# A graph network on one core: TensorE and ScalarE empty their pipeline at the end of each piece in layer L2

## The chip, the cores and the metric

The kernel runs on one core of one Trainium2 chip. The metric is the device time of one execution in microseconds (us). Five engines work in parallel, each through its own instruction list: TensorE (PE, with its weight loads as PEld), VectorE (DVE), ScalarE (ACT), GpSimd (POOL) and SyncE (SP). They meet at semaphores. Here POOL issues all indirect (gather and scatter) transfers and SP the plain ones.

## The reference

Four graph layers run one after the other over 12500 nodes with 32 features and 200000 edges; each starts from `h = relu(layernorm(x))` and adds its result to `x`. The layer in question is L2:

```python
def _mlp(h, W1, b1, W2, b2):
    return relu(relu(h @ W1 + b1) @ W2 + b2)
past, future = edge_index                       # src, dst
fwd_in = concat([h[future], h[past], edge_attr], axis=1)      # 200000 x 80
fwd_agg = segment_sum(_mlp(fwd_in, W1f, b1f, W2f, b2f), future)
bwd_in = concat([h[past], h[future], edge_attr], axis=1)
bwd_agg = segment_sum(_mlp(bwd_in, W1b, b1b, W2b, b2b), past)
x = x + _mlp(concat([fwd_agg, bwd_agg], axis=1), W1n, b1n, W2n, b2n)
```

## The kernel before

**Order of the work.** The layers follow one another in scopes. L0 first ranks the edges; then every layer takes the edges, padded to 128 x 1568 and sorted by destination, in PC = 28 pieces of CW = 56 columns. A column is 128 edges, and one indirect transfer moves one column.

**L2's edge pass** (lines 1179 to 1336) is the place of the change. For piece i, with u = i % 2 choosing one of two buffers each of `comb`, `starts`, `onward` and `message`:

- SP (L1208, L1211, L1215) loads `starts` and the edge attributes of the piece and stores the sums of piece i-2.
- POOL first issues the 56 gathers of piece i into `comb` (L1231), and only then, in the same turn of its loop, the 56 scatters of piece i-1 from `message` to `flow` (L1239). Ahead of the gathers stands a wait for piece i-2 to be transposed (`s_turned`); ahead of the scatters stand two waits: `s_out2` at i*14, which is that ScalarE has written every message of piece i-1, and `s_ids`, that VectorE has put in the edge names.
- VectorE expands the destination rows with 32 scans (L675, called at L1258), copies the names into `message` once the scatter of piece i-2 has landed (L1264, L1265), and then, when all messages of piece i-1 are there, makes the running sums with 32 more scans and copies the last column to `tail` (L1271).
- TensorE and ScalarE handle a piece in PG = 14 groups of GC = 4 columns, GT = 392 groups in all. One group t has three stages. T: four transposes of `comb` (L1312), read out by ScalarE as `feat` (L1281). H: the first layer's product (L1319), read out as `hid` (L1287). O: the bias and the second layer's products (L1326, L1329), read out as `onward` and `message` (L1297, L1298).

Both engines run a software pipeline that is written out in program order. Step t does T(t), H(t-1), O(t-2), and the steps run without a break over all 392 groups:

```python
for t in range(GT + 2):
    if t < GT:          # T(t); at t % PG == 0 TensorE waits for s_far2, the piece's gathers
    h = t - 1           # H(t-1)
    o = t - 2           # O(t-2)
```

So at the first group of piece i, t = 14i, TensorE waits for the gathers of piece i (L1310) with H(14i-1), O(14i-2) and O(14i-1), the last work of piece i-1, still behind it in its list.

Of the kernel before, what the change touches and what calls it, by code (L numbers as in the profile page):

```python
# [32 lines left out]
PC = NC // CW  # L33
# [6 lines left out]
def gnn_kernel(nc, x, src, dst, edge_attr, W0, b0, Wq, Wk, Wv, Wo, W1f, b1f, W2f, b2f, W1b, b1b, W2b, b2b,  # L40
               W1n, b1n, W2n, b2n, w3, fc_w, fc_b, bias3, out):
    ctx = ExitStack()
    with ctx:
        used = {}

        def unique(name):
            used[name] = used.get(name, 0) + 1
            return name if used[name] == 1 else f"{name}_{used[name]}"

        def sb(name, shape, dt, c=ctx):  # L50
            return c.enter_context(nc.sbuf_tensor(unique(name), shape, dt))
# [95 lines left out]
        with Scope() as c:  # L147
# [5 lines left out]
            with nc.Block() as block:  # L153
                @block.gpsimd
                def _(pool):
                    pool.iota(ioi[:, :], pattern=[[1, P]], base=0, channel_multiplier=0).then_inc(s_iota, 1)
                    pool.iota(iopi[:, :], pattern=[[0, 1]], base=0, channel_multiplier=1).then_inc(s_iota, 1)
# [1021 lines left out]
        with Scope() as c:  # L1179
            normalise("norm2", c)  # L1180
            FW = 2 * D + DE
            PG = CW // GC
            GT = PC * PG
            comb = [sb(f"comb{u}", [P, CW, FW], F32, c) for u in range(2)]
            starts = [sb(f"starts{u}", [P, CW, D], F32, c) for u in range(2)]
            onward = [sb(f"onward{u}", [P, CW, D], F32, c) for u in range(2)]
# [11 lines left out]
            with nc.Block() as block:  # L1198
# [74 lines left out]

                @block.scalar
                def _(act):
                    for t in range(GT + 2):
                        if t < GT:
                            if t >= 2:
                                act.wait_ge(s_hidden, t - 1)
                            act.wait_ge(s_turned, t + 1)  # L1280
                            act.activation(feat[t % 2][:, :], psum[t % 2][0:FW, :], ACT.Copy).then_inc(s_feat, 1)  # L1281
                        h = t - 1
                        if 0 <= h < GT:
                            if h >= 2:
                                act.wait_ge(s_msg, h - 1)
                            act.wait_ge(s_hidden, h + 1)
                            act.activation(hid[h % 2][:, :], psum[2 + h % 2][:, :], ACT.Relu, bias=b1c[:, 0:1]).then_inc(s_rect, 1)  # L1287
                        o = t - 2
                        if 0 <= o < GT:
                            i, u = o // PG, o // PG % 2  # L1290
                            at = slice(o % PG * GC, (o % PG + 1) * GC)
                            if o % PG == 0 and i >= 2:
                                act.wait_ge(s_kept2[u], i // 2 * 16)
                                act.wait_ge(s_flow[u], i // 2 * (16 * CW))
                            act.wait_ge(s_msg, o + 1)
                            both = psum[4 + o % 2][:, 0:GC * 2 * D].rearrange("p (c w) -> p c w", c=GC)
                            act.activation(onward[u][:, at, :], both[:, :, 0:D], ACT.Relu)  # L1297
                            act.activation(message[u][:, at, 0:D], both[:, :, D:2 * D], ACT.Relu).then_inc(s_out2, 1)  # L1298

                @block.tensor  # L1300
                def _(pe):
                    for t in range(GT + 2):
                        if t < GT:
                            i, u = t // PG, t // PG % 2
                            if t % PG == 0:
                                pe.wait_ge(s_attr2[u], (i // 2 + 1) * 16)
                                pe.wait_ge(s_expanded, i + 1)
                                pe.wait_ge(s_far2[u], (i // 2 + 1) * (16 * CW))
                            if t >= 2:
                                pe.wait_ge(s_feat, t - 1)  # L1310
                            for j in range(GC):
                                ins = pe.transpose(psum[t % 2][0:FW, j * P:(j + 1) * P], comb[u][:, t % PG * GC + j, :], ident[:, :])  # L1312
                            ins.then_inc(s_turned, 1)
                        h = t - 1
                        if 0 <= h < GT:
                            pe.wait_ge(s_feat, h + 1)
                            if h >= 2:
                                pe.wait_ge(s_rect, h - 1)
                            pe.matmul(psum[2 + h % 2][:, :], wflow[:, :], feat[h % 2][:, :], start=True, stop=True).then_inc(s_hidden, 1)  # L1319
                        o = t - 2  # L1320
                        if 0 <= o < GT:
                            pe.wait_ge(s_rect, o + 1)
                            if o >= 2:
                                pe.wait_ge(s_out2, o - 1)
                            bank = psum[4 + o % 2]
                            pe.matmul(bank[:, 0:GC * 2 * D], ones[0:1, :], b2r[:, :, :, :].rearrange("a c k w -> a (c k w)"), start=True, stop=False,  # L1326
                                      skip_group_check=True)
                            for j in range(GC):
                                ins = pe.matmul(bank[:, j * 2 * D:(j + 1) * 2 * D], hid[o % 2][:, j * P:(j + 1) * P], w2[:, :], start=False,  # L1329
                                                stop=True, skip_group_check=True)  # L1330
                            ins.then_inc(s_msg, 1)
# [189 lines left out]
```

## Time and profile before

| | us |
|---|---|
| median of 3 runs | 14674.05 |
| lowest and highest | 14668.87, 14679.53 |
| the profiled execution, its own time | 14668.93 |
| its span in the trace | 14667.1 |
| POOL busy in the span | 9939.5 (68%) |
| DVE, PE, ACT busy | 5828.2, 4849.5, 2294.5 |
| L2's edge pass, from its first gather to its last scatter | 7455.87 to 11764.67 |

The profiled execution is one of the program's executions and stands 5.1 us below the median. Busy counts only the instructions themselves; a wait or the time between two issues shows as idle time ahead of the next instruction, with what ended it. All positions are in us from the start of the span. "L" and a number is a line of the kernel, except in "L0" to "L3", which are the four layers.

### The profile page before, as it was taken

How to read it: one execution, taken by the hardware profiler on the slowest of the kernel's cores; microseconds unless marked ns; L12 is line 12 of the kernel's file. 1: busy time of each engine (PE TensorE's matmuls, PEld its weight loads, DVE VectorE, ACT ScalarE, POOL GpSimd, SP SyncE). 2: the span in 40 equal slices, each digit the busy share in tenths (PEclk: the TensorE clock that was granted, in tenths of full speed). 3: DMA queues.
4: the chain of work that ended last, by engine and by line, in shares of the span. 5: the costliest groups of instructions: out<-in, count | busy, mean ns of one | idle time of the engine just before them, and what ended most of it. 6: DMA issues, size and time to landing. Idle time of an engine off the chain costs nothing. (4 is left out here: it accounts for less than half of the span.)

```text
span 14667.1 us, 94505 instructions
## 1 busy us (share of the span) xinstructions
PE 4849.5 (33%) x26613; PEld 3291.4 (22%) x26940; DVE 5828.2 (40%) x17287; ACT 2294.5 (16%) x6585; POOL 9939.5 (68%) x10211
## 2 busy tenths in 40 slices
PE   3565555056554200000034545545545401000002
PEld 2444444044443100000012323323323200000002
DVE  7976666166666133333200101001001061565562
ACT  0233333044443000000011111111111100000000
POOL 0377777777777577777576676776766645777773
PEclk9877777577887555555555555555555555555555
DMA  0122222211221122222111111111111143222221
GB/s 12 33 60 47 51 47 51 71 54 54 57 58 45 28 53 55 54 54 54 30 34 25 30 27 30 27 25 30 27 25 30 21 153 13 70 72 78 70 70 47
DMA packets 902045, 685.63 MB, mean 47 GB/s; under 512 B 670168, under 2 KB 827992, under 8 KB 894360
## 3 DMA queue, kind: packets, MB, share of 16 engines
q1 hardware_dynamic: 571952, 487.83, 11.5%
q0 software_dynamic: 326560, 191.43, 7.9%
q8 instruction: 223, 3.65, 0.1%
q14 instruction: 294, 2.41, 0.1%
q10 hardware_dynamic: 3016, 0.31, 0.0%
HBM read 373.74 MB, written 305.14 MB: 46 GB/s over the span
## 5 line engine op out<-in xcount | busy, mean ns | idle before, releaser
L571 POOL DMA_INDIRECT rec<-slot,place x1568 | 1673.2, 1067 | 1032.5 <-DMA slot<-in_edge_attr_dram 554.8
L1239 POOL DMA_INDIRECT flow<-message,turn x1568 | 1502.7, 958 | 848.0 <-issue 470.2
L823 POOL DMA_INDIRECT got<-table,far x1568 | 1539.2, 982 | 495.9 <-issue 477.6
L964 POOL DMA_INDIRECT l1got<-table,far x1568 | 1498.0, 955 | 500.6 <-issue 500.6
L964 POOL DMA_INDIRECT l3got<-table,far x1568 | 1481.0, 944 | 499.7 <-issue 499.7
L1231 POOL DMA_INDIRECT comb<-table,far x1568 | 1480.6, 944 | 477.9 <-issue 477.9
L1054 PE MATMUL banks<-fix_diag,ones 128*128 128x512 f32 x4 | 4.1, 1141 | 4316.0 <-DVE fix_diag L1078 4316.0
L1312 PE MATMUL banks<-ident,comb 128*80 128x128 f32 x1568 | 410.2, 417 | 2215.3 <-DMA comb<-table,far 2215.3
L675 DVE TENSOR_TENSOR_SCAN onward<-banks,tail,onward 128x56 f32<-128x56 f32 x864 | 197.4, 309 | 2196.9 <-ACT message L1298 2196.9
L1054 PEld LDWEIGHTS banks<-fix_diag,ones 128*128 128x128 f32 x4 | 1.0, 310 | 4316.7 <-DVE fix_diag L1078 4316.7
L1020 DVE TENSOR_TENSOR_SCAN l3out<-banks,tail,l3out 128x56 f32<-128x56 f32 x3564 | 804.9, 311 | 0.9
L405 PE MATMUL banks<-rank0base,rank0Of 128*128 128x98 f32 x3136 | 801.1, 347 | 0.0
L1312 PEld LDWEIGHTS banks<-ident,comb 128*80 128x80 f32 x1568 | 297.9, 211 | 2238.7 <-issue 2220.4
L1329 PE MATMUL banks<-w,hid 128*128 128x64 f32 x3136 | 761.6, 423 | 0.0
L405 PE MATMUL banks<-rank1base,rank1Of 128*128 128x98 f32 x3136 | 745.8, 325 | 0.0
L1329 PEld LDWEIGHTS banks<-w,hid 128*128 128x128 f32 x3136 | 688.5, 323 | 251.0 <-issue 251.0
L1319 PE MATMUL banks<-feat,wflow 80*128 80x512 f32 x784 | 740.0, 1047 | 0.0
L1281 ACT ACTIVATE feat<-banks 80x512 f32<-80x512 f32 x392 | 232.1, 592 | 2380.7 <-PE banks L1312 2380.2
L405 PEld LDWEIGHTS banks<-rank0base,rank0Of 128*128 128x128 f32 x3136 | 599.7, 238 | 0.0
L1264 DVE COPY message<-far 128x56 int32<-128x56 int32 x28 | 6.3, 226 | 1470.5 <-DMA flow<-message,turn 1470.4
L1122 DVE TENSOR_TENSOR l1near<-l1near,l1got 128x1792 f32<-128x1792 f32 x28 | 57.0, 2037 | 1289.1 <-DMA l1got<-table,far 1289.1
L205 DVE TENSOR_TENSOR rank0A<-low,iob 128x512 bf16<-128x512 bf16 x784 | 541.6, 691 | 31.3 <-DMA rank0row<-lows 29.8
(311 smaller groups left out, 13453.9 us busy)
## 6 DMA issues: line engine op xcount, KB each, us to landing
sums<-l3out SPq DMA_DIRECT2D x28, 3808.0 KB, 11.4
rank0row<-lows SPq DMA_DIRECT2D x56, 896.0 KB, 4.9
rank1row<-lows SPq DMA_DIRECT2D x56, 896.0 KB
sums<-l1out SPq DMA_DIRECT2D x28, 1120.0 KB, 4.2
spread<-zeros SPq DMA_DIRECT2D x126, 224.0 KB
came<-flow SPq DMA_DIRECT2D x28, 952.0 KB, 6.7
rec<-slot,place POOLq DMA_INDIRECT x1568
got<-table,far POOLq DMA_INDIRECT x1568
```

The source lines that it names most:

```text
L205: dve.tensor_tensor(self.A[u][:, :, :], self.low[:, at].unsqueeze(2).to_broadcast([P, GC, P]), iob[:, :].unsqueeze(1).to_broadcast([P, GC, ...
L405: pe.matmul(R, self.Of[h % 2][:, j, :], self.base[n % 2][:, :], start=True, stop=False, skip_group_check=True)
L571: pool.indirect_dma_start(rec, bass.IndirectOffsetOnAxis(ap=place[u][:, j:j + 1], axis=0), slots[u][:, j, :], None).then_inc(s_put[u], 16)
L823: pool.indirect_dma_start(got[i % 3][:, j, :], None, table0, bass.IndirectOffsetOnAxis(ap=far[0][:, i * CW + j:i * CW + j + 1], axis=0))\
L964: pool.indirect_dma_start(self.gots[i % 2][:, j, :], None, self.table, bass.IndirectOffsetOnAxis(ap=far[self.k][:, i * CW + j:i * CW + j + ...
L1020: ins = dve.tensor_tensor_scan(out[:, :, f], self.fall[u][:, :, h], out[:, :, f], 0.0 if i == 0 else tail[:, f:f + 1], ALU.mult, ALU.add)
L1231: pool.indirect_dma_start(comb[i % 2][:, j, 0:D], None, table2, bass.IndirectOffsetOnAxis(ap=far[0][:, i * CW + j:i * CW + j + 1], axis=0))\
L1239: pool.indirect_dma_start(flow, bass.IndirectOffsetOnAxis(ap=turn[:, at:at + 1], axis=0), message[(i - 1) % 2][:, j, :], None).then_inc(s_ ...
L1281: act.activation(feat[t % 2][:, :], psum[t % 2][0:FW, :], ACT.Copy).then_inc(s_feat, 1)
L1312: ins = pe.transpose(psum[t % 2][0:FW, j * P:(j + 1) * P], comb[u][:, t % PG * GC + j, :], ident[:, :])
L1319: pe.matmul(psum[2 + h % 2][:, :], wflow[:, :], feat[h % 2][:, :], start=True, stop=True).then_inc(s_hidden, 1)
L1329: ins = pe.matmul(bank[:, j * 2 * D:(j + 1) * 2 * D], hid[o % 2][:, j * P:(j + 1) * P], w2[:, :], start=False, stop=True, skip_group_check ...
```

## The change

A generator gives both engines their steps. It runs over the pieces, and in each over PG + 2 = 16 steps, so that the last two steps of a piece do only H and O of its last groups. The bodies of the stages, their waits, their buffers and the number of instructions stay as they are; the order of the stages in the two instruction lists is all that changes. POOL's, VectorE's and SP's lists are not touched.

```diff
+            def piece_steps():
+
+                for i in range(PC):
+                    for q in range(PG + 2):
+                        t = i * PG + q
+                        yield t if q < PG else None, t - 1 if 1 <= q <= PG else None, t - 2 if q >= 2 else None
...
                 @block.scalar
                 def _(act):
-                    for t in range(GT + 2):
-                        if t < GT:
+                    for t, h, o in piece_steps():
+                        if t is not None:
...
-                        h = t - 1
-                        if 0 <= h < GT:
+                        if h is not None:
...
-                        o = t - 2
-                        if 0 <= o < GT:
+                        if o is not None:
...
                 @block.tensor
                 def _(pe):
-                    for t in range(GT + 2):
-                        if t < GT:
+                    for t, h, o in piece_steps():
+                        if t is not None:
...
-                        h = t - 1
-                        if 0 <= h < GT:
+                        if h is not None:
...
-                        o = t - 2
-                        if 0 <= o < GT:
+                        if o is not None:
```

## Rows read from the trace of the kernel before

**Rows 1.** The page's part 2: busy tenths of POOL in 40 slices of the span.
```profile
POOL 0377777777777577777576676776766645777773
```

**Rows 2.** POOL's groups, whole span: line, operation, xcount | busy us, mean ns | idle before.
```profile
L571 POOL DMA_INDIRECT rec<-slot,place x1568 | 1673.2, 1067 | 1032.5 <-DMA slot<-in_edge_attr_dram 554.8 <-issue 477.4 <-DVE place L346 0.3
```

**Rows 3.** Waits in L2, 7455:11780: who <- for whom: us in total, times, longest.
```profile
PE banks L1312 <- DMA comb<-table,far: 2215.3, 28, 221.0
...
POOL flow L1239 <- ACT message L1298: 377.8, 28, 14.0
```

**Rows 4.** Groups of POOL's instructions in L2, 7455:11780.
```profile
L1239 POOL DMA_INDIRECT flow<-message,turn x1568 | 1502.7, 958 | 848.0 <-issue 470.2 <-ACT message L1298 377.8
L1231 POOL DMA_INDIRECT comb<-table,far x1568 | 1480.6, 944 | 477.9 <-issue 477.9
```

**Rows 5.** Timeline where piece 13's gathers end: start, duration (us), instruction, [idle before].
```profile
9445.56 0.94 POOL L1231 DMA_INDIRECT comb<-table,far  x1 [0.30 <-issue]
...
9448.36 1.05 PE L1312 MATMUL banks<-ident,comb 128*80 128x128 f32 x4 [75.70 <-DMA comb<-table,far]
...
9460.28 7.31 DVE L675 TENSOR_TENSOR_SCAN onward<-banks,tail,onward 128x56 f32<-128x56 f32 x32 [82.13 <-ACT message L1298]
...
9460.53 0.99 POOL L1239 DMA_INDIRECT flow<-message,turn  x1 [14.03 <-ACT message L1298]
```

**Rows 6.** Timeline of POOL where piece 12's scatters end and piece 14's gathers begin.
```profile
9530.02 0.96 POOL L1239 DMA_INDIRECT flow<-message,turn  x1 [0.30 <-issue]
9531.28 0.98 POOL L1231 DMA_INDIRECT comb<-table,far  x1 [0.31 <-issue]
```

**Rows 7.** Timeline of POOL: the next first scatter, 9610:9620.
```profile
9614.71 0.99 POOL L1239 DMA_INDIRECT flow<-message,turn  x1 [13.79 <-ACT message L1298]
```

**Rows 8.** Timeline of all engines, the last piece's burst begins, 11600:11610.
```profile
11604.42 0.94 POOL L1231 DMA_INDIRECT comb<-table,far  x1 [0.30 <-issue]
...
11606.94 1.05 PE L1312 MATMUL banks<-ident,comb 128*80 128x128 f32 x4 [75.45 <-DMA comb<-table,far]
```

**Rows 9.** Timeline of all engines where that burst ends, 11678:11700.
```profile
11679.82 1.06 PE L1312 MATMUL banks<-ident,comb 128*80 128x128 f32 x4
...
11688.61 0.96 POOL L1239 DMA_INDIRECT flow<-message,turn  x1 [0.30 <-issue]
...
11693.75 0.27 ACT L1298 ACTIVATE message<-banks 128x128 f32<-128x128 f32 x1
...
11694.29 0.96 POOL L1239 DMA_INDIRECT flow<-message,turn  x1 [4.73 <-ACT message L1298]
```

**Rows 10.** Timeline of the first piece's burst, 7524:7545.
```profile
7527.05 1.90 PE L1312 MATMUL banks<-ident,comb 128*80 128x128 f32 x8 [221.00 <-DMA comb<-table,far]
...
7530.65 1.04 PE L1312 MATMUL banks<-ident,comb 128*80 128x128 f32 x4
...
7534.05 0.60 PE L1312 MATMUL banks<-ident,comb 128*80 128x128 f32 x4
...
7537.00 0.60 PE L1312 MATMUL banks<-ident,comb 128*80 128x128 f32 x4
```

**Rows 11.** Windows: stretch, length, busy us (xcount) by engine, PEclk, DMA share, GB/s.
```profile
7535.00:7560.00 25.00, 25.00 (x135) 15.51 (x133) 0.00 (x0) 14.83 (x34) 18.91 (x21) 1.00 0.09 14
7609.00:11619.00 4010.00, 2045.88 (x5826) 1232.06 (x5825) 402.04 (x1795) 628.13 (x1456) 2770.31 (x2912) 0.50 0.14 27
9460.40:9614.60 154.20, 78.70 (x227) 47.40 (x225) 15.55 (x70) 24.16 (x56) 106.55 (x112) 0.50 0.14 28
```

**Rows 12.** Timeline in L1: gathers of POOL beside two kinds of DVE instruction.
```profile
6835.75 2.02 DVE L1122 TENSOR_TENSOR l1near<-l1near,l1got 128x1792 f32<-128x1792 f32 x1 [44.77 <-DMA l1got<-table,far]
6837.46 1.13 POOL L964 DMA_INDIRECT l1got<-table,far  x1 [2.11 <-issue]
...
6854.24 7.31 DVE L996 TENSOR_TENSOR_SCAN l1near<-banks,l1ncar,l1near 128x56 f32<-128x56 f32 x32
6855.27 0.95 POOL L964 DMA_INDIRECT l1got<-table,far  x1 [0.30 <-issue]
```

## The prediction

> **What bounds the kernel now.** I read the page first. Its 40 slices show no engine at its limit, but POOL at six or seven tenths in nearly all of them [rows 1]. The gaps between its instructions explain the rest: in L2 its 3136 transfers are busy for 958 or 944 ns each and have 0.30 us of idle time "issue" ahead of each, 470.2 and 477.9 us in all [rows 4]. So a POOL that never waits issues one transfer per 1.26 us (scatter) or 1.25 us (gather). I take these 0.30 us as part of the price of a transfer.
>
> Next come the waits of L2. POOL has one kind of any size: the scatter L1239 waits for ScalarE's message L1298, 377.8 us in 28 times [rows 3]. TensorE in turn waits 2215.3 us in 28 times for the gathers, some 75 us ahead of each piece's burst [rows 3, 5]. So the edge pass is bound by POOL, and TensorE has half of each piece free, yet POOL waits for it once per piece.
>
> The timeline tells why. The last gather of piece 13 ends at 9445.56 + 0.94 = 9446.50; TensorE starts at 9448.36; the first scatter of piece 12 starts only at 9460.53, behind 14.03 us of idle time [rows 5]. The message for which it waits belongs to the piece before. Its last H and O stand behind T(14i) in TensorE's list, and that T waits for the very gathers just issued. POOL's own issues are done, but the scatter has to wait for a landing (1.86 us to TensorE's start) and two steps of the pipeline. From scatter to gather no such gap stands: 0.31 us, though a wait stands there too, long fulfilled [rows 6].
>
> **The change part by part.** Let G be the end of a piece's last gather.
>
> *The waits at the 27 inner borders.* The last of the 28 waits is of another kind and only 4.73 us [rows 9]; the other 27 make 377.8 - 4.73 = 373.1 us, 13.82 each. After the change O(14i-1) stands ahead of T(14i). The messages of a piece are then complete at the latest some 82 us after its G (worked out below), while POOL asks for them one period later. A period is 9614.71 - 9460.53 = 154.18 us now [rows 5, 7], and without the wait 154.18 - 13.79 + 0.30 = 140.7; by the groups 56 x 1.258 + 56 x 1.249 = 140.4. So the wait is met 59 us early, and what is left of it is the price of a fulfilled wait. No row shows that ahead of a scatter. The nearest is the border the other way, 0.31 [rows 6]; the far ones are 0 and the 2.11 us in L1, which has a cause of its own [rows 12]. I take 0.30 like every issue: 27 x 0.30 = 8.1, gain 373.1 - 8.1 = **365.0 us**. With 0.90 instead the gain would be 16 less, with 2.11 it would be 49 less, with 0 it would be 8 more.
>
> *The last piece.* Scatter 27 has no gather ahead of it; it waits for TensorE's burst itself. Now: G is 11604.42 + 0.94 = 11605.36, the burst starts at 11606.94, its 14th T at 11679.82 (13 steps of 5.606), the last message ends at 11694.02, and scatter 27 starts at 11694.29, when POOL has stood for 4.73 [rows 8, 9]. After the change scatter 26 starts 13.5 us earlier against G and ends at G + 0.3 + 70.5 = G + 70.8, so the burst must be done by then. It gets shorter in two ways. It no longer carries three leftovers of piece 26 between its first steps, but fills as in piece 0, where the third T started 3.60 us after the first [rows 10]. At the slow clock that gives 3.60 + 11 x 5.606 + 14.2 (14th T to last message) = 79.5 us, so G + 1.6 + 79.5 = G + 81.1 and a last wait of 10.6 instead of 4.73.
>
> *The clock.* In piece 0 the burst opened with eight transposes in a row and H behind them, TensorE ran without a gap, and from the second half of the fill on its steps took 2.95 us instead of 5.6 [rows 10], at a granted clock of 1.00, the 2.4 GHz level. In the bursts of all later pieces the granted clock was 0.50, 1.2 GHz, throughout, although TensorE was busy for 78.7 us of a 154 us period [rows 11]. What differs is the opening: T, H, then the small products of two O, with waits between. The change gives every piece the opening of piece 0. I therefore expect the fast clock in most bursts. Then the 14th T comes 3.60 + 3.40 + 10 x 2.95 = 36.5 us after the first, the last message at most 14.2 later, G + 52.3: before G + 70.8. Even a burst that turns fast after nine of its steps is in time. POOL's last wait then shrinks from 4.73 to 0.30: **4.4 us**. The Trainium skill's page "TensorE: Matmul & The Clock Gate" (Part 1) says that the slow clock is the default and that activity releases it. By that alone every one of the 28 bursts would be fast already, which 27 of them contradict at 0.50 [rows 11]; by it, and by piece 0, the denser opening makes it likelier still.
>
> *What moves elsewhere.* Fill and drain per piece cost TensorE and ScalarE a few us; at no more than 80 us of work in a period of 140.7 they lie under POOL's transfers. If POOL were not there, they would cost (3.60 + 11 x 5.606 + 13.7) - 14 x 5.606 = 0.5 us per piece. VectorE's 15.55 us per period move: its sums of piece i-1 now stand behind the names of piece i, which wait until scatter i-2 has landed, so both blocks of 32 scans come beside gathers instead of scatters. Counted from the G of piece i-1 they are done by about G + 98 and needed by the transposes of piece i+1 at G + 281. SP's loads and stores follow VectorE, earlier than now. I cost all of this at nothing; what is late next is nobody, POOL just issues.
>
> *The sum.* 365.0 + 4.4 = 369.4 us. The profiled execution would go from 14668.9 to 14299.5; its own time is 5.1 under the median shown, so I forecast 14674.05 - 369.4 = **14304.7 us** for the median.
>
> **The rivals.**
>
> 1. *The slow clock stays* in the last burst, as in 27 of 28 now. For it: those 27 bursts. Against: none had the opening of piece 0. The last wait is 10.6, the total gain 365.0 - 5.9 = 359.1: 14315.0. Chance 0.16.
>
> 2. *POOL needs its pause.* With no break between 56 gathers and 56 scatters, each transfer might cost more, as in L571, POOL's dearest group at 1067 ns [rows 2]. At that price on every one: 1568 x (0.109 + 0.123) = 364 us, which eats the gain: 14669, no change. Against it: the 56 scatters and 56 gathers on either side of the border that has no pause run at their usual price [rows 6], and the DMA engines have a share of 0.14 [rows 11]. Chance 0.03. A part of it, or a wait that comes back at a third of its size, would stand near 14400 or above; 0.05.
>
> 3. *The other side: VectorE's scans stop POOL's gathers.* In L1 a DVE instruction of 2.02 us holds the next gather back by 2.11 us [rows 12], so the two exclude each other there. If the scans, now beside gathers, did so for their whole 15.55 us per period, POOL would lose 28 x 15.55 = 435 us against a gain of 369: 14740, slower by 0.4%. It decides from 369.4 / 28 = 13.2 us of stop per piece. Against it: a block of 32 scans of the same shape and length, 7.31 us, ran in L1 beside gathers that kept 0.30 and 0.95 [rows 12]. The Trainium skill's page "SBUF — State Buffer" (Who interferes with whom) says that a DVE instruction with two inputs in SBUF contends with GpSimd and one with a single input there does not; L1's gap agrees, and the scans have their mask in PSUM. Chance 0.02.
>
> That the change doesn't do what it says is out: the generator yields each T, H and O once and in order, and each wait it meets is on work ahead of it in the new order too.
>
> **How the numbers follow.** Forecast 0.74, slow clock 0.16, partial return 0.05, no change 0.03, slower 0.02. The range has the first two: from 14304.7 down by the 8 us of a free wait and some 5 for the scatter of the runs (14669 to 14680), 14292; from 14315.0 up by the 16 us of the dearer fulfilled wait, 14331. Their chance is 0.90, and the tails of the bounds take it toward 0.8. About 0.2%, 29 us, is what a measurement of this kernel can tell from no change. Faster 0.95, same 0.03, slower 0.02.
>
> **What would show it.** In the trace after: "POOL flow <- ACT message" gone or with one entry near 10 us; L1239's idle time 848 down to some 475; the distance between first scatters 140.7; TensorE's granted clock above 0.50 in most bursts, and its wait for the gathers up from 75 to some 95 us per piece (62 if the clock stays slow); L1239 and L1231 still at 958 and 944. I am wrong if first scatters stand more than 142 us apart, if the two means grow by over 20 ns, or if another wait of POOL appears in L2.

## The result, and the profile after

The changed kernel takes 14320.76 us (median of 4 runs, 14318.89 to 14326.65) against 14675.04 before (median of 4): a ratio of 0.976, with a 95% interval of 0.9743 to 0.9776, or 354 us less. The forecast was 14304.7, in a range of 14292 to 14331.

| us | before | after | forecast |
|---|---|---|---|
| median | 14675.04 | 14320.76 | 14304.7 |
| profiled execution, its own time | 14668.93 | 14326.65 | 14299.5 |
| its span | 14667.1 | 14324.8 | |
| L2, start of the first gather to start of the last scatter | 4307.8 | 3962.3 | |
| ahead of that, behind that | 7455.9, 2903.4 | 7457.7, 2904.8 | same |
| idle time of POOL from messages in L2 | 377.8 | 22.3 | 0 |

The whole gain is in L2: 4307.8 - 3962.3 = 345.5 us in these two traces. The two profiled executions differ by 342.3 us and the medians by 354: the one before stands 6 us below its median, the one after 6 us above. After the change the lines have moved: L1238 is the gather (before L1231), L1246 the scatter (L1239), L1303 the message (L1298), L1317 the transposes (L1312), L1271 the names (L1264).

The waits of L2 in the changed kernel, 7455 to 11425, who waited for whom, us in total, times, longest; they answer to [rows 3]:

```profile
DVE message L1271 <- DMA flow<-message,turn: 3021.9, 26, 127.4
...
PE banks L1317 <- DMA comb<-table,far: 1862.4, 27, 221.1
...
POOL flow L1246 <- issue: 477.9, 1566, 0.9
...
POOL flow L1246 <- ACT message L1303: 22.3, 2, 11.6
```

Of 28 waits for a message two are left, and they make 22.3 us. All the others are in the "issue" row, whose longest is 0.9: a fulfilled wait costs what any issue costs. VectorE's wait for the scatter's landing has doubled (it was 1470.4 in 26 times) and costs nothing; VectorE now stands at the names, and the sums of the piece before come only after them.

POOL's groups in the same stretch, against [rows 4]:

```profile
L1246 POOL DMA_INDIRECT flow<-message,turn x1568 | 1503.9, 959 | 500.2 <-issue 477.9 <-ACT message L1303 22.3
L1238 POOL DMA_INDIRECT comb<-table,far x1568 | 1481.8, 945 | 477.7 <-issue 477.7
```

The idle time ahead of the scatters went from 848.0 to 500 us. The transfers themselves are 1 ns longer each in this trace (958 to 959, 944 to 945), 2.4 us in all; in the third trace of the same kernel (below) they are back at 958 and 944, so this does not come from the missing pause.

An inner border, the last one, against [rows 5]: start, duration, instruction, idle time before.

```profile
11268.07 0.94 POOL L1238 DMA_INDIRECT comb<-table,far  x1 [0.30 <-issue]
11269.32 0.99 POOL L1246 DMA_INDIRECT flow<-message,turn  x1 [0.30 <-issue]
...
11270.73 1.90 PE L1317 MATMUL banks<-ident,comb 128*80 128x128 f32 x8 [61.82 <-DMA comb<-table,far]
```

The scatter follows the last gather after 0.30 us and is on its way before TensorE has even seen the gathers land. TensorE's line is the opening of a piece, eight transposes in a row, and it had idled for 61.82 us. From one burst to the next it takes 9159.04 - 9018.28 = 140.76 us; 154.18 before.

The two waits that are left, at the first border and ahead of the last piece's scatters:

```profile
7608.91 0.99 POOL L1246 DMA_INDIRECT flow<-message,turn  x1 [11.58 <-ACT message L1303]
...
7610.80 0.97 POOL L1246 DMA_INDIRECT flow<-message,turn  x1 [0.90 <-issue]
```

```profile
11350.54 0.96 POOL L1246 DMA_INDIRECT flow<-message,turn  x1 [10.74 <-ACT message L1303]
```

And the windows of three bursts (stretch, length, busy us of PE, PEld, DVE, ACT and POOL with their instructions, PEclk, DMA share, GB/s): the first, one in the middle and the last, against [rows 11].

```profile
7528.90:7608.40 79.50, 79.48 (x228) 48.23 (x229) 0.00 (x0) 24.18 (x56) 51.95 (x55) 0.50 0.14 18
8455.30:8500.00 44.70, 44.63 (x222) 28.12 (x222) 0.00 (x0) 23.59 (x54) 33.98 (x36) 0.92 0.18 25
11270.70:11350.30 79.60, 79.05 (x224) 47.63 (x224) 0.00 (x1) 24.18 (x56) 52.64 (x55) 0.50 0.06 13
```

The first and last burst ran at a granted clock of 0.50 and took 80 us; the one in the middle opened slow, then had 1.00, and took 45.9 from its first transpose to its last message (the window leaves out the last 1.3). Windows laid on each of the 28 bursts show 1.00 in this one alone. That is the part that the forecast had otherwise.

### The profile page after: what moved, and what is told of

It is laid out like the page before. It is cut to its first block and busy times, and to the rows that moved or that the text cites. A ratio compares the mean times of both kernels' runs of the same rounds, so it can differ in the third digit from the quotient of the medians.

```text
span 14324.8 us, 94505 instructions
## 1 busy us (share of the span) xinstructions
PE 4871.2 (34%) x26613; PEld 3311.3 (23%) x26940; DVE 5833.0 (41%) x17287; ACT 2297.1 (16%) x6585; POOL 9944.1 (69%) x10211
## 5 line engine op out<-in xcount | busy, mean ns | idle before, releaser
L823 POOL DMA_INDIRECT got<-table,far x1568 | 1540.5, 982 | 495.6 <-issue 477.4
L1246 POOL DMA_INDIRECT flow<-message,turn x1568 | 1503.9, 959 | 500.2 <-issue 477.9
L1238 POOL DMA_INDIRECT comb<-table,far x1568 | 1481.8, 945 | 477.7 <-issue 477.7
L1271 DVE COPY message<-far 128x56 int32<-128x56 int32 x28 | 8.0, 287 | 3022.0 <-DMA flow<-message,turn 3021.9
L1317 PE MATMUL banks<-ident,comb 128*80 128x128 f32 x1568 | 404.2, 416 | 1862.4 <-DMA comb<-table,far 1862.4
L1317 PEld LDWEIGHTS banks<-ident,comb 128*80 128x80 f32 x1568 | 296.7, 208 | 1918.6 <-issue 1885.2
L405 PEld LDWEIGHTS banks<-rank1base,rank1Of 128*128 128x128 f32 x3136 | 563.3, 224 | 0.0
```

Source lines behind the costliest of these rows:

```text
L405: pe.matmul(R, self.Of[h % 2][:, j, :], self.base[n % 2][:, :], start=True, stop=False, skip_group_check=True)
L823: pool.indirect_dma_start(got[i % 3][:, j, :], None, table0, bass.IndirectOffsetOnAxis(ap=far[0][:, i * CW + j:i * CW + j + 1], axis=0))\
L1238: pool.indirect_dma_start(comb[i % 2][:, j, 0:D], None, table2, bass.IndirectOffsetOnAxis(ap=far[0][:, i * CW + j:i * CW + j + 1], axis=0))\
L1246: pool.indirect_dma_start(flow, bass.IndirectOffsetOnAxis(ap=turn[:, at:at + 1], axis=0), message[(i - 1) % 2][:, j, :], None).then_inc(s_ ...
```

## The experiments

Two theories stood against each other. **A**: POOL's wait for messages at each border is the price, and what is left of it hangs on TensorE's clock in the first and last burst. **C**: the gain comes from TensorE, ScalarE and VectorE having their work done earlier. To these came a question on the clock (**B**) and one on what emptying costs by itself (**D**).

**The changed kernel again.** No edit; a second trace, and the yardstick for the next three.

> The changed kernel once more, on the chip of the next three, as their yardstick, and for a second trace of its clock. Theory A (the wait of the scatters at the borders was the price, and what is left of it at the first and the last piece depends on TensorE's clock in these two bursts): about 14320 us, with 26 waits at 0.30; the first scatter waits 11.6 us if the first burst is at 0.50 and 0.3 if it is fast, the last 10.7 or 0.3 likewise. Theory B (the eight transposes in a row at the opening bring the fast clock, and the first trace was an exception): most bursts at 1.00, and both waits near 0.3, 14299.

Measured: 14324.15 us (14314.32 to 14330.77); the traced execution has a span of 14312.5 and L2 of 3948.5, 13.8 less than in the first trace. One wait for a message is left, the last:

```profile
L1246 POOL DMA_INDIRECT flow<-message,turn x1568 | 1502.7, 958 | 488.5 <-issue 477.8 <-ACT message L1303 10.7
```

By a window on each burst, the first had 1.00 here and two later ones as well, 25 had 0.50. So the first wait follows the first burst's clock as A has it, worth 11 us from one execution to the next; most of the rest of the 13.8 us is in the transfers, 958 and 944 ns here. B falls: the opening alone brings the fast clock in few bursts.

**The old order, scatters one piece later.** TensorE and ScalarE as before the change; POOL's loop scatters piece i-2 behind the gathers of piece i, from three message buffers.

```diff
-            message = [sb(f"message{u}", [P, CW, MW], F32, c) for u in range(2)]
+            message = [sb(f"message{u}", [P, CW, MW], F32, c) for u in range(3)]
...
-                    for i in range(PC + 1):
+                    for i in range(PC + 2):
...
-                        if i >= 1:
-                            pool.wait_ge(s_out2, i * PG)
-                            pool.wait_ge(s_ids, i)
+                        if i >= 2:
+                            pool.wait_ge(s_out2, (i - 1) * PG)
+                            pool.wait_ge(s_ids, i - 1)
```

> The order of TensorE and ScalarE as before the change, but a third message buffer, and POOL scatters piece i-2 behind the gathers of piece i. Theory A: the messages that POOL asks for are a whole period old, so all 28 waits go, though nothing is emptied: 377.8 - 28 x 0.30 = 369.4 less, 14306 us, period 140.7. Rival C (the gain comes from TensorE, ScalarE and VectorE having their messages and sums earlier, so that their own chain is shorter): here they stay as late as before, behind the next gathers, so most of the period of 154.2 stays, 14600 or more.

Measured: 14303.7 us (14300.23 to 14305.83), ratio 0.9747 (0.9731 to 0.9764). POOL's groups:

```profile
L1240 POOL DMA_INDIRECT flow<-message,turn x1568 | 1502.8, 958 | 478.1 <-issue 478.1
...
L1232 POOL DMA_INDIRECT comb<-table,far x1568 | 1480.7, 944 | 479.5 <-issue 479.5
```

No wait for a message is left, though nothing is emptied, and L2 takes 3939.8. This decides for A and against C: the order of TensorE and ScalarE matters only in that it makes POOL wait.

**Both.** The changed kernel with the later scatters of the last experiment.

> The changed kernel with the third message buffer and the scatters two pieces behind. Theory A: the border waits are gone already, so only the waits of the first and the last piece go, 22.3 - 0.6 = 21.7 us less than the changed kernel at a slow clock in these bursts: 14299 to 14306, the same as the old order with later scatters. Rival C: both parts add, well below 14300.

Measured: 14301.39 us (14299.38 to 14305.96), L2 3939.6. The same as the old order with later scatters, within 0.2 us in L2: the two edits take away the same waits and don't add up.

**A denser opening.** In the changed kernel, in front of each piece's first transposes and behind the wait for its gathers:

```diff
+                            if t % PG == 0:
+                                for n in range(16):
+                                    pe.matmul(psum[t % 2][:, :], identb[:, :], earlier[:, :, :].rearrange("p c e -> p (c e)"), start=True,
+                                              stop=True)
                             for j in range(GC):
```

> The changed kernel with 16 idle bf16 products of 512 columns in front of the first transposes of each piece, some 7 us of work at the slow clock without a gap; nobody uses their result. If a denser opening brings the fast clock: PEclk 1.00 in nearly all 28 bursts, a burst of 52 us or less with them, the first and last wait at 0.3, 21.7 us less than the changed kernel: 14299. If the clock does not follow the opening: bursts stay at 0.50 and are 7 us longer, and the first and last wait grow by 7 each, 14335.

Measured: 14296.66 us (14293.38 to 14301.46), L2 3937.9, no wait for a message. The clock row of the page (40 slices of the span, tenths of full speed), first of the changed kernel, then of this one; L2 begins in slice 21 and ends in slice 32:

```profile
PEclk9976777577777555555555555555555555555555
```

```profile
PEclk9977777577777555555556666666666655555555
```

L2's slices read 6 in place of 5, since now all 28 bursts run at 1.00 for some 41 to 44 us of each 140. Against the changed kernel measured beside it (14324.15) the median is 27 us less, where 21.7 was expected. In L2 itself it is 3962.3 - 3937.9 = 24.4 against the first trace, and 3960.4 - 3937.9 = 22.5 against the third (below), which has both waits too and its transfers at 958 and 944 ns as here. The rest is of the size by which executions of one kernel differ.

**Only at both ends.** The same 16 products in the first and the last piece only: `if t in (0, GT - PG):`.

> The 16 idle products stand only in front of the first and the last piece's transposes. Theory A says that only these two bursts' clock counts: both fast, both waits at 0.30, L2's edge pass as long as with the products in all pieces (3938 us from first gather to last scatter) though the other 26 bursts stay at 0.50; 14297 to 14302. If the fast clock of the inner bursts had a part in what the dense openings gained, this one stays near the changed kernel, 14315 or more.

Measured: 14299.01 us (14292.38 to 14303.9), L2 3938.2, 0.3 us from the 3937.9 with products in every piece, though only 4 bursts of 28 were fast.

```profile
POOL flow L1246 <- issue: 478.1, 1568, 0.3
```

All 1568 scatters are in the "issue" row. So the clock of the 26 inner bursts is worth nothing here, and that of the two outer ones 3960.4 - 3938.2 = 22.2 us against the third trace of the changed kernel, nearly all of it the two waits (22.3 - 0.6 = 21.7). Against the first trace it is 24.1, since its transfers were 1 ns longer each.

**How dense it must be.** Four and eight products in place of 16 (`range(4)`, `range(8)`), and the changed kernel a third time.

> As with the dense openings, but 4 products a piece instead of 16, some 1.7 us of work. If the fast clock follows from how long the opening keeps TensorE busy without a gap, part of the 28 bursts are fast: more than the 1 and 3 of the two traces of the changed kernel, fewer than 28. If any product with a full array at the opening is enough: all 28.

> 8 products a piece, some 3.4 us. By length without a gap: more bursts are fast than with 4, perhaps all. If they are as few as with 4, length does not decide.

> The changed kernel a third time for its clock: whether the first burst is fast again (it was slow in the first trace and fast in the second), with a first scatter that waits 11.6 us when it is slow and 0.3 when it is fast, and how many of the 27 other bursts are fast (1 and 2 before).

Measured in one run each: 14295.77, 14309.42 and 14322.33 us.

| opening | bursts of 28 at 1.00 | L2, us |
|---|---|---|
| as changed, first trace | 1 | 3962.3 |
| as changed, second | 3, the first among them | 3948.5 |
| as changed, third | 3 | 3960.4 |
| 4 products ahead | 22, first and last among them | 3938.1 |
| 8 products ahead | 28 | 3940.9 |
| 16 products ahead | 28 | 3937.9 |

The more products stand in front, the more bursts are fast; with 4 the result was as expected for a clock that follows the length of the opening, and not for one that any such product brings. These are counts from one trace each. The products differ from the transposes in kind as well, and whether their number, their kind or their time does it was not separated. The third trace of the changed kernel has both waits again, 22.3 us, as the first.

**Every second border.** `for i in range(0, PC, 2)` with 2 * PG + 2 steps in `piece_steps`. This one and the next were measured apart from the others, with a median of before of their own.

> The pipeline is emptied only behind every second piece (behind 1, 3, 5, ...), in both engines. Theory A (each border's wait is priced by itself): the 14 scatters that follow the gathers of an odd piece wait 13.8 us as before, the first of them included, the 13 others 0.30, and the last scatter 4.7 as before. Sum 193.2 + 3.9 + 4.7 = 202 against 377.8: 176 us less than before, 14499. Rival (a wait that is taken away comes back at the next border, so that only a complete change helps): the 14 remaining waits grow toward 27 us and the time stays near 14675.

Measured: 14523.93 us against 14691.38 before, ratio 0.9889 (0.986 to 0.9917). POOL's waits in L2:

```profile
POOL flow L1246 <- issue: 473.5, 1553, 0.9
...
POOL flow L1246 <- ACT message L1303: 198.5, 15, 14.1
```

The fifteen are fourteen of 13.7 to 14.1 us, at the borders that are not emptied, and the last of 4.62, as expected. They make 198.5 us, and none has grown toward 27. Each border is priced by itself. L2 is 168.3 us shorter than in the trace before, where 176 were expected; POOL's transfers were 2 to 3 ns longer each in this trace (961 and 946), which is 7 us. The time is 25 us above the 14499 expected: besides these 7, the stretches ahead of and behind L2 took 7469.8 and 2908.3 us, 19 more than in the trace before, and before itself took 14691.38 in this measurement.

**Every group.** The generator yields `t, t, t` for each of the 392 groups.

> The pipeline is emptied behind each of the 392 groups: T, H and O of one group, then the next. From the rows of the kernel before one group alone takes 1.14 + 0.59 + 0.06 + 2.01 + 0.69 + 0.06 + 1.15 + 1.76 = 7.5 us instead of 5.6, a burst 105.5 us instead of 80. Theory A (emptying is free as long as a burst fits the period of 140.7): the 26 inner waits stay at 0.30, only the first and last wait grow by 25 or 26 each, to 37 and 36: 14372 us. Rival D (emptying costs on the path): 392 x 1.9 = 745 more than the changed kernel, 15065.

Measured: 14402.28 us against 14691.38, ratio 0.9806 (0.9777 to 0.9834). L2 takes 4022.7, 60 more than in the changed kernel. TensorE's timeline of one group:

```profile
9000.94 2.08 PE L1321 MATMUL banks<-feat,wflow 80*128 80x512 f32 x2 [0.74 <-ACT feat L1286]
9003.85 1.22 PE L1327 MATMUL banks<-b2r,ones 1*128 1x256 f32 x2 [0.84 <-ACT hid L1291]
9005.00 1.97 PE L1330 MATMUL banks<-w,hid 128*128 128x64 f32 x8
9006.76 1.06 PE L1315 MATMUL banks<-ident,comb 128*80 128x128 f32 x4
9008.57 2.08 PE L1321 MATMUL banks<-feat,wflow 80*128 80x512 f32 x2 [0.74 <-ACT feat L1286]
```

From one H to the next are 7.63 us instead of 5.61, with idle time ahead of H and of the bias product. A burst is then 107 us, and only the two outer waits feel it:

```profile
7644.78 0.99 POOL L1244 DMA_INDIRECT flow<-message,turn  x1 [39.18 <-ACT message L1301]
```

39.18 at the first border and 38.59 at the last, 77.8 in all where 73 were expected, and 0.30 at the 26 others. D falls: of the 60 us, 77.8 - 22.3 = 55.5 are these two waits and the other 5 POOL's transfers, 961 and 946 ns here as in the experiment before. So 392 emptyings cost some 55 us, not 745, and they cost them where POOL has less than a full period of its own work to do. The time is 30 us above the 14372 expected: 5 of them are in the two waits, 7 in the transfers against the trace before, and 15 outside L2.

## Why the prediction was right, and where it was off

**The mechanism** was right, with its size. The 26 inner borders went from 13.8 to 0.30 as put. The experiment with later scatters took the same waits away by another way, and the one with every second border took away half of them, so the cause is shown and not only fitting. The period came out at 140.76, forecast 140.7.

**The first border** was the first wrong step. The forecast counted it with the 26 others: "POOL asks for them one period later". It doesn't at the first: behind the gathers of piece 0 POOL has no scatter to issue, so the gathers of piece 1 follow at once, and the cover is 70 us instead of 140.7. Before the change this could not be seen, since that wait was 14.0 us like its neighbours and for their reason, the transposes of piece 1 ahead of the last messages of piece 0. With a burst of 80 us, 11.58 us are left of it.

**The clock** was the second. The forecast took the fast clock of piece 0 for a consequence of its opening, on one burst. The same opening brought it in 1, 3 and 3 of 28 bursts in three traces. So the last wait grew to 10.74, where the slow-clock rival had 10.6, and that rival's condition was the one that held; its time, 14315.0, lacks only the first border's 11.3. That would give 14326.3 for the median, 5.5 above the measured one, and 14668.9 - 359.1 + 11.3 = 14321.1 for the profiled execution, which took 14326.65; executions of this kernel differ by as much. The second trace, whose first burst was fast, has a span 12.3 us shorter than the first. In the series of 0, 4 and 8 products the fast clock came in 1 to 3, 22 and 28 of 28 bursts. The Trainium skill's page "TensorE: Matmul & The Clock Gate" (Part 1) says that activity releases the slow clock; the series agrees, and the first window above, 0.50 while TensorE was busy for 79.48 of 79.50 us, shows that busy time as the profile counts it doesn't tell whether it will.

**The sum.** Waits and issues: 377.8 - 22.3 - 26 x 0.30 = 347.7 us in the profiled executions, less 2.4 for the longer transfers, is 345.3; L2 shows 345.5. The term that the forecast put at 369.4 was 22 us too large, all of it in two waits of 28. For the profiled execution the forecast was 27 us too low (these 22, 2.4 for the transfers and 3.2 outside L2), for the median 16.

**Luck.** That 14320.76 lies in the range is in part luck. The upper end, 14331, had 16 us of room for a dearer fulfilled wait; that wait cost 0.30 as forecast, and the room was used by a wait at the first border that the forecast had put at nothing.

**The rivals.** POOL does not need its pause: the two groups stand at 958 and 944 ns in the third trace, as before, and no more than 1 ns above it in the first, where this rival needed 116. VectorE's scans did move beside the gathers, as the changed kernel's timeline has it:

```profile
9097.82 0.94 POOL L1238 DMA_INDIRECT comb<-table,far  x1 [0.30 <-issue]
9097.85 2.36 DVE L675 TENSOR_TENSOR_SCAN onward<-banks,tail,onward 128x56 f32<-128x56 f32 x10 [6.48 <-ACT message L1303]
9099.07 0.94 POOL L1238 DMA_INDIRECT comb<-table,far  x1 [0.30 <-issue]
```

and the gathers kept 944 to 945 ns: 343 of them ran beside a scan, with a mean of 944. But the row that the forecast took as the case for this rival, the 2.11 us in L1 [rows 12], does not show what was read in it. POOL's last transfer ahead of the gap ended at 6834.41 + 0.94 = 6835.35, before the VectorE instruction began at 6835.75, so the gap did not begin with it (see the last section). That VectorE instruction does hold gathers back, but it shows in their length, as one piece earlier in the same trace, that of the kernel before:

```profile
6764.91 2.06 DVE L1122 TENSOR_TENSOR l1near<-l1near,l1got 128x1792 f32<-128x1792 f32 x1 [45.91 <-DMA l1got<-table,far]
6764.92 0.94 POOL L964 DMA_INDIRECT l1got<-table,far  x1 [0.30 <-issue]
6766.16 1.62 POOL L964 DMA_INDIRECT l1got<-table,far  x1 [0.30 <-issue]
```

In the 14 pieces of L1 where it has gathers beside it and no gap, one of them takes 1.6 to 2.8 us instead of 0.94. So the forecast was right that the two get in each other's way and that the scans don't, and read it from the wrong row.

**What the forecast said would be seen**: L1239's idle time at some 475 (500, with the two waits), TensorE's wait at 62 us with the slow clock (61.8). TensorE's granted clock above 0.50 in most bursts was not seen. The waits for messages have two entries near 11 us, where none or one near 10 was forecast. No new wait of POOL appeared.

## What to carry to other kernels

Where one engine's queue holds work for two pieces in turn, look at what stands ahead of the old piece's last results in the producer's program order: a software pipeline that runs on over the border ties them to the next piece's transfers, and the queue that bounds the kernel pays for it. Two cures are worth the same at the inner borders, emptying the pipeline (which needs a burst, emptied, to fit under the bounding queue's work) or letting the consumer lag one piece more (which needs a buffer); here emptying 392 times instead of 28 still gained 289 us. Price the first and last piece apart from the rest, since their cover is another, and don't take a clock from one burst.

Of the versions run, the changed kernel with 16 idle products at both ends (14299.01) or in each piece (14296.66) is the fastest of those with four runs, 23 and 27 us below the changed kernel measured beside it; the single run with four products (14295.77) is no different from it. Without such products the one with both edits (14301.39) comes within 5 us and the old order with later scatters (14303.7) within 7. The four runs of each of these versions lie 6 to 12 us apart and their ranges overlap, so the order among them is not settled.

## What the runs showed of the hardware that was not expected

**A gap of 2 us in long runs of gathers.** With scatters one piece later, pieces 0, 1 and 2 are gathered in a row, and the second gather of piece 2, the 114th, comes late. POOL's timeline of the kernel with the old order:

```profile
7593.53 0.94 POOL L1232 DMA_INDIRECT comb<-table,far  x1 [0.30 <-issue]
7596.42 0.94 POOL L1232 DMA_INDIRECT comb<-table,far  x1 [1.95 <-issue]
7597.66 0.94 POOL L1232 DMA_INDIRECT comb<-table,far  x1 [0.31 <-issue]
```

1.95 us of idle time, with no instruction of VectorE between 7590 and 7602, and its semaphore long reached. In L1 and L3, where only gathers are issued, gaps of 1.9 to 2.1 us stand ahead of the 114th gather and then 112 gathers apart. So the 2.11 us of [rows 12] probably have little to do with the VectorE instruction beside them, whose own length of 2.02 us made it look so. Where gathers and scatters alternate in L2, no such gap stands in any trace. Nor does one stand in the 1568 gathers in a row of L0, L823, which have 0.30 us ahead of all but the first and take 982 ns on average instead of 944; so a long run of gathers is not enough. What it is was not tried.

**A clock that rarely comes.** 80 us of TensorE without idle time in the trace stayed at 1.2 GHz in 25 to 27 bursts of 28, and four products in front turned 22 of 28. Why the first burst of L2 was fast in five of the seven traces that have its opening unaltered, and the others, with the same opening, in 11 of 147 (six traces), was not found: the first has 221 us of idle time ahead of it where the others have 62.

Which of the others are fast does not look like chance. Counted from 0, the six slow bursts with four products are those of pieces 2, 7, 11, 16, 20 and 25, five and four apart in turn. In the third trace of the changed kernel the fast ones are 3, 12 and 21, nine apart; in the second 17 and 26, and with products at both ends 13 and 22, nine apart again. The traces that fit less well are the first, with 7 alone, the one with both edits, with 9 and 23, and the one with every second border, with 10. With a burst every 140.7 us, this suggests that the moment at which a burst starts has a part in whether it turns fast; against what it is measured no run shows.
